# The start value of the score banks of a cross-attention kernel: a spread row copied in by ScalarE in place of a product with ones

## The chip, the cores and the metric

One core of one Trainium2 chip. The metric is the device time of one execution in microseconds; the median of the runs is given beside the time of the one execution that was profiled.

## What is computed

A transformer block in fp32: layer norm, self attention, layer norm, cross attention with a context, layer norm, a gated feed-forward part. Batch 8, 256 rows of 128, 16 heads of 64, a context of 1601 rows of 96. The cross attention is what matters here:

```
q = (x @ wq).reshape(B, Sq, 16, 64);  k = (cond @ wk)...;  v = (cond @ wv)...
attn = softmax(einsum('bqhd,bkhd->bhqk', q, k) * 64 ** -0.5)
out  = einsum('bhqk,bkhd->bqhd', attn, v).reshape(B, Sq, 1024) @ wo + bo
```

## The kernel before

Everything stays on the chip. The stages are the self attention (to about 350 us), the cross attention (to about 1745 us) and the feed-forward part. In the cross stage the work goes in 64 pairs of heads (8 batches, 8 pairs `hp` each; `pr.g` numbers them), 2 x 256 queries beside each other in the 512 columns of a PSUM bank. A pair has 13 tiles of 128 context rows. Each engine's order is written out by hand, tile step by tile step (`body` of each engine), and TensorE, ScalarE and VectorE run 3, 2 and 1 tiles ahead of the step's number (`LEAD_PE`, `LEAD_ACT`, `LEAD_DVE`); semaphores alone hold them together.

The scores are kept in three PSUM banks that take turns. A bank gets minus the maximum of each query once per pair; then tile t's products add the scores of tile t less those of tile t-3 that stood in the same bank. So only the first three tiles of a pair need a start value, and `scores` (L1607 to L1609) makes it by a product of a matrix of ones with the row of minus maxima, with `start=True`, which overwrites the bank; four products of 256 columns follow (L1614).

The row comes from the maxima: TensorE's products L1578 and VectorE's reductions (L1153, L1163) for the pair after next (`ahead` = 2) end about when the next pair begins. Then `row` on SyncE's queue (L513 to L528) gathers the 128 x 4 values of `negm` by four transfers of 128 single values into row 96 of `ct_hi`, block of 128 queries by block. Behind it on the same queue stand the kappa rows (`kap_rows`, L530 to L537, four transfers of 32 partitions each into `a_both` and `x_new`, which the score products read), at a batch's last pair also `load_end` and `d_rows`, and at its first pair, ahead of the row, the load of the next context (`load_context`).

ScalarE, per tile: two exponentials from the bank, one to `p_32` (L880), one rounded to `p_hi` (L881, which counts `exp_done`). In between: copies of kappa at steps 5 to 8, of the rest of the queries (`q_lo`, L831) at step 10, of the sum of values (`u_sb`, L873) when the pair's last value product (L1634) is done, and of the next queries (`q_hi`, L864) behind tile 2. VectorE takes p_lo = p - p_hi (L1172). TensorE adds the values by three products a tile (L1640, L1641, L1643).

Of the kernel before, what the change touches and what calls it, by code (L numbers as in the profile page):

```python
# [40 lines left out]
P = 128  # L41
# [75 lines left out]
def build(nc, x, ctx, w, out):  # L117
# [15 lines left out]
    with ExitStack() as stack:  # L133
# [6 lines left out]
        def sem(name):  # L140
            return stack.enter_context(nc.semaphore(name))
# [56 lines left out]
        def flat(t):  # L198
# [7 lines left out]
        dk_hi = flat(raw[:, 1:3]).bitcast(F32R)  # L206
        dk_lo = flat(w1[:])

        CT_A = 11
        ct32 = wt.rearrange("p a c d -> p (a c d)")[0:DC, SKP:SKP + CT_A * P]  # L210
        ct32_end = sb("ct32_end", [DC, (CT - CT_A) * P])
# [32 lines left out]
            sem(n) for n in ("wr_ready", "wr_done", "wk_done", "diff_done", "d_ready", "dhi_done", "dlo_done",  # L244
                             "kap_ready", "kap_done", "qr_ready", "qr_done"))
        c32_done, c32_diff = sem("c32_done"), sem("c32_diff")
        kap_in = [sem(f"kap_in{n}") for n in range(2)]
        d_in = [sem(f"d_in{n}") for n in range(4)]
        end_in = sem("end_in")
# [260 lines left out]
        def mrows(sp, st):  # L510
            s = S[st.name]

            def row(pr):  # L513

                if st is SELF:
                    sp.wait_ge(s["mx_read"], mx_count(st, pr) + st.mx_groups)
                elif not (isinstance(pr.g, int) and pr.g == 0):
                    sp.wait_ge(s["negm_ready"], pr.g)
                q = pr.hp % st.nq
                for j in range(4):  # L520
                    if st is CROSS and isinstance(pr.g, int) and pr.g == 0:

                        sp.wait_ge(s["quarter_ready"], j + 1)
                    if st is SELF:
                        dst = q_hi[AUG:AUG + 1, q, j * P:(j + 1) * P]
                    else:
                        dst = ct_hi[AUG:AUG + 1, pr.bs % 2, m_row(pr)][:, j * P:(j + 1) * P]
                    sp.dma_start(dst.bitcast(F32), negm[:, q, j:j + 1].bitcast(F32)).then_inc(s["mrow_in"][q], 16)  # L528

            def kap_rows(pr, n, parts=range(4)):  # L530

                sp.wait_ge(kap_done, 4 * pr.g + 2 * n + 2)
                if pr.g > 0:
                    sp.wait_ge(s["scores_ready"], (pr.g - 1) * CT + (7, CT)[n])
                for i in parts:
                    sp.dma_start(x_stat[i][DC:P, KAP_IN[n]].bitcast(F32),
                                 kap[QROWS * i:QROWS * i + QROWS, KAP_IN[n]].bitcast(F32)).then_inc(kap_in[n], 16)  # L537

            def d_rows(b, n, parts=(x_old, x_new)):

# [7 lines left out]
            def body(pr, last):  # L548
# [7 lines left out]
                if st is CROSS:  # L556
                    after = pr.next(1, last)
                    new = pr.hp == NP_ - 1 and not last
                    if after and pr.g > 0:
                        row(after)  # L560
                    if new:
                        load_end(sp, pr.b + 1, (pr.bs + 1) % 2)
                        d_rows(pr.b + 1, 0)
                        d_rows(pr.b + 1, 1)
                    if after:
                        kap_rows(after, 0)
                    if after and pr.g == 0:
# [226 lines left out]
        def _(act):  # L794
# [20 lines left out]
            def d_high(n, b, bank):  # L815
# [3 lines left out]
                act.wait_ge(d_ready, b * 4 + n + 1)  # L819
                copy(dk_hi[0:DC, dcols(n)], bank[0:DC, 0:dwidth(n)]).then_inc(dhi_done, 1)  # L820

            def kap_copy(pr, n, bank):

                act.wait_ge(kap_ready, 4 * pr.g + n + 1)
                copy(kap[:, dcols(n)], bank[:, 0:dwidth(n)]).then_inc(kap_done, 1)
# [40 lines left out]
            def attention(st):  # L866
# [17 lines left out]
                def body(pr, last):  # L884
                    steps, nxt = plan(st, pr, last)
                    for t in range(st.nt):
# [2 lines left out]
                        ahead = tile_ahead(st, pr, t, LEAD_ACT, last)  # L889
                        if ahead:  # L890
                            exponentials(*ahead)
                        for what, arg in steps[t]:
                            if what == "z":
                                z_parts(st, pr.b + 1, (pr.bs + 1) % 2, z_bank[st])
# [76 lines left out]
        def _(dve):  # L971
            v = nc.vector

            def d_low(n, b, bank):

                dve.wait_ge(dhi_done, b * 4 + n + 1)
                v.tensor_tensor(out=dk_lo[0:DC, dcols(n)], in0=bank[0:DC, 0:dwidth(n)],
                                in1=dk_hi[0:DC, dcols(n)].bitcast(F32), op=ALU.subtract).then_inc(dlo_done, 1)

            def context_copy(n, b, bank):  # L980

# [158 lines left out]
            def maxima(st, pr, groups, mx=None):  # L1140
                s, k = S[st.name], pr.hp % st.nq
                mx = mx or mx_banks[st]
                for n in groups:
                    dve.wait_ge(s["mx_ready"], mx_count(st, pr) + n + 1)
                    if n == 0:

                        dve.wait_ge(s["mrow_in"][k], count(pr.g // st.nq * 64))
# [17 lines left out]
            def attention(st):  # L1165
# [9 lines left out]
                def body(pr, last):  # L1175
                    steps, nxt = plan(st, pr, last)
                    for t in range(st.nt):
                        ahead = tile_ahead(st, pr, t, LEAD_DVE, last)
                        if ahead:
                            low_part(*ahead)  # L1180
                        for what, arg in steps[t]:
# [139 lines left out]
        def _(pe):  # L1321
# [260 lines left out]
            def attention(st):  # L1582
                s = S[st.name]

                def scores(pr, t):
                    kp, k = pr.bs % 2, pr.hp % st.nq
                    if t == 0:

                        pe.wait_ge(s["mrow_in"][k], (pr.g // st.nq + 1) * 64)
# [13 lines left out]
                    if pr.hp == 0:  # L1603
                        for n in range(4):
                            if t == DGROUPS[n][0]:
                                pe.wait_ge(d_in[n], 16 * D_DMAS * (pr.b + 1))
                    if t < NSB:  # L1607

                        mm(dst[:], ones0[:], ct_hi[:, kp, m_row(pr)], start=True, stop=False)  # L1609

                    for part, q in enumerate((q_hi, q_lo)):
                        for hh in range(PAIR):
                            h = slice(hh * SQ, hh * SQ + SQ)
                            ins = mm(dst[:, h], x_stat[2 * hh + part][:, c], q[:, k, h], start=False, stop=(part, hh) == (1, 1),  # L1614
                                     skip_group_check=t >= NSB)
                    ins.then_inc(s["scores_ready"], 1)

                def values(pr, t):
# [229 lines left out]
```

## Time and profile before

| | us |
|---|---|
| median of 3 runs | 1791.46 (1788.97 to 1793.9) |
| profiled execution, its time | 1791.98 |
| its span, first to last instruction | 1789.8 |

| engine | busy us | share |
|---|---|---|
| TensorE (PE) | 1768.4 | 99% |
| VectorE (DVE) | 1453.7 | 81% |
| ScalarE (ACT) | 1448.2 | 81% |
| GpSimd (POOL) | 441.0 | 25% |

The granted clock of TensorE is 1.00 of full speed over the whole span. How to read it: the shares are those of the whole span. A row of the timeline gives start, length, engine, line, operation, output and input; an idle time ahead of an instruction stands in brackets with what ended it. Lengths on one engine overlap, so what an instruction costs its engine is the step from its start to the next start.

### The profile page before, as it was taken

Reading aid. Unit: us, or ns where it says so; the run is one execution under the profiler, and the core shown is the slowest. Engines: PE = TensorE matmul, PEld = TensorE weight load, DVE = VectorE, ACT = ScalarE, POOL = GpSimd, SP = SyncE. Lnnn points to the kernel's source line nnn. Section 1 sums busy time; section 2 is a strip of 40 time slices with the busy share of each in tenths; the row PEclk is TensorE's granted clock in tenths of the full one; section 3 lists DMA queues with packets and bytes.
Section 4 is the critical chain, followed back from the end, with each engine's and each line's share of the span. In section 5 each row is a group of like instructions: output and inputs, shape, how many; then the busy total and the mean of one; then the engine's idle time right before and its main releaser. Section 6 shows DMA issues by size and latency. Waiting matters only on the chain.

```text
span 1789.8 us, 32265 instructions
## 1 busy us (share of the span) xinstructions
PE 1768.4 (99%) x10746; PEld 1532.0 (86%) x10746; DVE 1453.7 (81%) x2907; ACT 1448.2 (81%) x3164; POOL 441.0 (25%) x487
## 2 busy tenths in 40 slices
PE   8999999999999999999999999999999999999999
PEld 7888888878888888888888888888888888888877
DVE  6777777778888888888888888888888888888864
ACT  4778888868888887888888888888888888888883
POOL 1343333312230241024102421241223022301001
PEclk9999999999999999999999999999999999999999
DMA  5000010221123213212421141114111411131110
GB/s 131 1 2 2 9 34 2 39 52 40 39 70 86 45 40 86 66 41 47 100 52 40 39 112 40 39 42 120 40 40 43 116 40 40 40 98 39 40 39 24
DMA packets 137250, 90.16 MB, mean 50 GB/s; under 512 B 100160, under 2 KB 113344, under 8 KB 137088
## 3 DMA queue, kind: packets, MB, share of 16 engines
q1 hardware_dynamic: 136672, 87.98, 22.1%
q8 instruction: 88, 1.44, 0.3%
q14 instruction: 74, 0.61, 0.1%
q10 hardware_dynamic: 416, 0.13, 0.0%
HBM read 11.08 MB, written 1.05 MB: 7 GB/s over the span
## 4 chain that ended last, share of the span: by engine, by line
PE 92%; DMA 2%; SPq 2%; DVE 1%; ACT 1%; issue 1%; POOL 0%; ACTq 0%; DVEq 0%; POOLq 0%
PE bank L1614 21%; PE bank L1640 11%; PE bank L1643 11%; PE bank L1641 11%; PE bank L1578 10%; PE bank L1534 6%; PE bank L1609 3%; PE bank L1367 3%; PE bank L1574 2%; PE bank L1555 2%; PE bank L1557 2%; PE bank L1556 2%; PE bank L1595 2%; DMA x_new<-wt 2%; PE bank L1596 1%; PE bank L1597 1%
## 5 line engine op out<-in xcount | busy, mean ns | idle before, releaser
L1172 DVE TENSOR_TENSOR p_lo<-p,p_hi 128x512 fp32r<-128x512 f32 (+1 forms) x960 | 688.6, 718 | 11.1 <-ACT p_hi L881 10.3
L1153 DVE TENSOR_REDUCE mxp<-bank 128x1 f32<-128x400 f32 (+1 forms) x1024 | 560.6, 569 | 143.1 <-PE bank L1578 132.1
L880 ACT ACTIVATE p<-bank 128x512 f32<-128x512 f32 x960 | 587.9, 612 | 16.9 <-PE bank L1614 14.3
L881 ACT ACTIVATE p_hi<-bank 128x512 fp32r<-128x512 f32 x960 | 596.3, 621 | 0.0
L1578 PE MATMUL bank<-ct_hi,q_hi 96*128 96x400 f32 (+1 forms) x1024 | 320.0, 353 | 2.7 <-DVE mxp L1153 2.6
L745 POOL TENSOR_TENSOR o_sum<-o_sb,o_sum 128x256 f32<-128x256 f32 x112 | 89.3, 798 | 942.2 <-ACT o_sb L847 942.2
L1640 PE MATMUL bank<-p_hi,cn_hi 128*97 128x512 f32 x768 | 312.1, 406 | 0.4 <-ACT u_sb L796 0.4
L1643 PE MATMUL bank<-p_lo,cn_hi 128*97 128x512 f32 x768 | 302.8, 394 | 0.2 <-DVE p_lo L1172 0.2
L1641 PE MATMUL bank<-p_hi,cn_lo 128*97 128x512 f32 x768 | 301.7, 393 | 0.0
L1614 PE MATMUL bank<-q_lo,a_both 128*128 128x256 f32 x832 | 234.0, 281 | 0.0
L1614 PE MATMUL bank<-q_hi,x_new 128*128 128x256 f32 x832 | 233.8, 281 | 0.0
L1614 PE MATMUL bank<-q_hi,a_both 128*128 128x256 f32 x832 | 233.5, 281 | 0.0
L1614 PE MATMUL bank<-q_lo,x_new 128*128 128x256 f32 x832 | 233.4, 281 | 0.0
L1614 PEld LDWEIGHTS bank<-q_hi,a_both 128*128 128x128 f32 x832 | 156.8, 188 | 51.5
L1614 PEld LDWEIGHTS bank<-q_hi,x_new 128*128 128x128 f32 x832 | 157.0, 189 | 36.7
L1578 PEld LDWEIGHTS bank<-ct_hi,q_hi 96*128 96x128 f32 x1024 | 176.7, 189 | 7.4 <-DVE mxp L1153 5.3
L796 ACT ACTIVATE wt<-bank 128x512 fp32r<-128x512 f32 (+3 forms) x259 | 134.8, 520 | 55.5 <-PE bank L1367 45.9
L1643 PEld LDWEIGHTS bank<-p_lo,cn_hi 128*97 128x97 f32 x768 | 124.5, 162 | 53.7 <-DVE p_lo L1172 0.9
L847 ACT ACTIVATE o_sb<-bank,rden 128x128 f32<-128x128 f32 x512 | 145.8, 371 | 28.1 <-DVE rden L1094 22.6
L1614 PEld LDWEIGHTS bank<-q_lo,x_new 128*128 128x128 f32 x832 | 156.5, 188 | 0.0
L1614 PEld LDWEIGHTS bank<-q_lo,a_both 128*128 128x128 f32 x832 | 156.5, 188 | 0.0
L1137 DVE TENSOR_TENSOR q_lo<-bank,q_hi 128x512 fp32r<-128x512 f32 (+1 forms) x128 | 88.2, 689 | 83.9 <-ACT q_hi L796 83.7
(153 smaller groups left out, 2830.2 us busy)
## 6 DMA issues: line engine op xcount, KB each, us to landing
x_new<-wt SPq DMA_DIRECT2D x128, 112.0 KB, 2.2
a_both<-wt SPq DMA_DIRECT2D x128, 112.0 KB, 2.2
x_new<-wt SPq DMA_DIRECT2D x128, 96.0 KB, 2.1
a_both<-wt SPq DMA_DIRECT2D x128, 96.0 KB, 2.1
x_new<-raw SPq DMA_DIRECT2D x16, 384.0 KB, 5.2
a_both<-raw SPq DMA_DIRECT2D x16, 384.0 KB, 4.5
craw<-in_ctx SPq DMA_DIRECT2D x8, 576.0 KB
q_hi<-negm SPq DMA_DIRECT2D x256, 0.5 KB, 2.0
```

The costliest lines, as they stand in the source:

```text
L796: return nc.scalar.activation(dst, src, ACT.Copy)
L847: i = nc.scalar.activation(o_sb[:, hh, j, :], bank[:, j * (D + 2):j * (D + 2) + D], ACT.Copy, scale=rden[:, QT * hh + j:QT * hh + j + 1])
L880: nc.scalar.activation(p_32[0:kr, k, :], s_ps[bank][0:kr, :], ACT.Exp, scale=SCALE)
L881: nc.scalar.activation(p_hi[0:kr, k, :], s_ps[bank][0:kr, :], ACT.Exp, scale=SCALE).then_inc(s["exp_done"], 1)
L1153: v.tensor_reduce(mxp[:, k, n // 4, n % 4:n % 4 + 1], mx[n % len(mx)][:, 0:MXW[n % 4]], AX.X, ALU.max).then_inc(s["mx_read"], 1)
L1172: v.tensor_tensor(out=p_lo[0:kr, k, :], in0=p_32[0:kr, k, :], in1=p_hi[0:kr, k, :].bitcast(F32), op=ALU.subtract).then_inc(s["plo_done"], 1)
L1534: ins = mm(bank[:, j * (D + 2):(j + 1) * (D + 2)], u_sb[0:st.drows, hp % 2, c:c + P], bm[0:st.drows, h, :], start=True, stop=True)
L1578: ins = mm(mx[n % len(mx)][:, 0:xw], q_hi[0:DC, k, c:c + P], ct_hi[0:DC, kp, x0:x0 + xw], start=True, stop=True)
L1614: ins = mm(dst[:, h], x_stat[2 * hh + part][:, c], q[:, k, h], start=False, stop=(part, hh) == (1, 1), skip_group_check=t >= NSB)
L1640: mm(dst, vh, p_hi[0:kr, k, :], start=t == 0, stop=False)
L1641: mm(dst, vl, p_hi[0:kr, k, :], start=False, stop=False)
L1643: mm(dst, vh, p_lo[0:kr, k, :], start=False, stop=t == st.nt - 1).then_inc(s["pv_done"], 1)
```

## The change

From the third pair on (`PLAIN = 2`) the product with ones is left out. In its place:

- The row goes out in one transfer instead of four, 16 bytes from each of 128 partitions, so that it lies query by query (value 4c + j is query c of block j).
- Two more transfers on the same queue, each behind a wait for the one before, spread the row over the 128 partitions of one of two buffers (`mb`, the space of `zn_hi` and `zn_lo`, which only the self stage uses): `spread_row` into 16 partitions, `spread_rest` from these into the other 112.
- ScalarE copies the buffer into each of the three banks (`seed_scores`), reading with a step of four values so that the bank has it block by block. Each copy waits for the transfers (`mb_in`) and for the second exponential of the tile that held the bank last (`exp_done`).
- TensorE waits for the copy (`seeded`) in place of making the product; its four score products add to what is there.

```diff
+        def by_block(bank):
+            return bank[:].rearrange("p (j c) -> p j c", j=4)
+        def by_query(rows):
+            return rows.rearrange("p (c j) -> p j c", j=4)
...
+        SEED_BY = ('act', 'act', 'act')
...
+                if st is CROSS and pr.g >= PLAIN:
+                    dst = ct_hi[AUG:AUG + 1, pr.bs % 2, m_row(pr)]
+                    sp.dma_start(dst.bitcast(F32), negm[:, q, :].bitcast(F32)).then_inc(s["mrow_in"][q], 16)
+                    return
...
+            def spread_row(pr):
+                sp.wait_ge(s["mrow_in"][pr.hp % st.nq], rows_in(st, pr))
+                dst, first = mb[pr.g % 2], P // FAN
+                src = ct_hi[AUG:AUG + 1, pr.bs % 2, m_row(pr)].bitcast(F32).rearrange("p (o c) -> p o c", o=1).to_broadcast([1, first, W])
+                sp.dma_start(dst[0:first], src).then_inc(mb_first[pr.g % 2], 16)
+            def spread_rest(pr):
+                dst, first = mb[pr.g % 2], P // FAN
+                sp.wait_ge(mb_first[pr.g % 2], 16 * (pr.g // 2))
+                src = dst[0:first].rearrange("p (o c) -> p o c", o=1).to_broadcast([first, FAN - 1, W])
+                sp.dma_start(dst[first:P], src).then_inc(mb_in[pr.g % 2], 16)
...
+                    spread = after and after.g >= PLAIN
                     if new:
                         load_end(sp, pr.b + 1, (pr.bs + 1) % 2)
+                    if spread:
+                        spread_row(after)
+                    if new:
                         d_rows(pr.b + 1, 0)
                         d_rows(pr.b + 1, 1)
+                    if spread:
+                        spread_rest(after)
                     if after:
                         kap_rows(after, 0)
...
+            def seed_scores(pr, t):
+                act.wait_ge(mb_in[pr.g % 2], 16 * (pr.g // 2))
+                act.wait_ge(S["cross"]["exp_done"], pr.g * CT + t - NSB + 1)
+                copy(by_block(s_ps[CROSS.bank(pr.g, t)]), by_query(mb[pr.g % 2])).then_inc(seeded[t], 1)
...
+                        after = pr.next(1, last)
+                        if st is CROSS and after and after.g >= PLAIN:
+                            n = t + LEAD_ACT + NSB - CT
+                            if n >= 0 and n < NSB and SEED_BY[n] == "act":
+                                seed_scores(after, n)
...
-                    if t < NSB:
-
+                    if t < NSB and pr.g < PLAIN:
                         mm(dst[:], ones0[:], ct_hi[:, kp, m_row(pr)], start=True, stop=False)
+                    if t < NSB and pr.g >= PLAIN:
+
+                        pe.wait_ge(seeded[t], pr.g - PLAIN + 1)
```

ScalarE at the end of a pair, before: L880 and L881 are the exponentials of tiles 11, 12, 0 and 1, L796 the copies.

```order
L796 ACTIVATE wt<-bank 128x256 [waits kap_ready]
L880 ACTIVATE p<-bank 128x512 [waits cross_pv_done,cross_scores_ready]
L881 ACTIVATE p_hi<-bank 128x512
L880 ACTIVATE p<-bank 128x512 [waits cross_pv_done,cross_scores_ready]
L881 ACTIVATE p_hi<-bank 128x512
L796 ACTIVATE q_lo<-bank 32x256 [waits qr_ready]
L796 ACTIVATE q_lo<-bank 32x256
L880 ACTIVATE p<-bank 128x512 [waits cross_pv_done,cross_scores_ready]
L881 ACTIVATE p_hi<-bank 128x512
L880 ACTIVATE p<-bank 128x512 [waits cross_pv_done,cross_scores_ready]
L881 ACTIVATE p_hi<-bank 128x512
L796 ACTIVATE u_sb<-bank 97x512 [waits cross_out_ready,cross_pv_done]
```

The same place now, from the second exponential of tile 10 to the q_lo copies (L934, L935 are the exponentials, L844 the copies; zn_lo is the buffer of the spread row):

```order
L935 ACTIVATE p_hi<-bank 128x512
L844 ACTIVATE bank<-zn_lo 128x512 [waits cross_exp_done,mb_in1]
L844 ACTIVATE wt<-bank 128x256 [waits kap_ready]
L934 ACTIVATE p<-bank 128x512 [waits cross_pv_done,cross_scores_ready]
L935 ACTIVATE p_hi<-bank 128x512
L844 ACTIVATE bank<-zn_lo 128x512 [waits cross_exp_done,mb_in1]
L934 ACTIVATE p<-bank 128x512 [waits cross_pv_done,cross_scores_ready]
L935 ACTIVATE p_hi<-bank 128x512
L844 ACTIVATE bank<-zn_lo 128x512 [waits cross_exp_done,mb_in1]
L844 ACTIVATE q_lo<-bank 32x256 [waits qr_ready]
L844 ACTIVATE q_lo<-bank 32x256
```

Three copies have come in, each behind the exponentials of tiles 10, 11 and 12, all of them ahead of the q_lo copies.

TensorE at the second tile of a pair, before:

```order
L1609 MATMUL bank<-ct_hi,ones 128x512 [waits cross_exp_done]
L1614 MATMUL bank<-q_hi,a_both 128x256
L1614 MATMUL bank<-q_hi,x_new 128x256
L1614 MATMUL bank<-q_lo,a_both 128x256
L1614 MATMUL bank<-q_lo,x_new 128x256
```

The same place now (L1686 are the score products):

```order
L1686 MATMUL bank<-q_hi,a_both 128x256 [waits seeded1,cross_exp_done]
L1686 MATMUL bank<-q_hi,x_new 128x256
L1686 MATMUL bank<-q_lo,a_both 128x256
L1686 MATMUL bank<-q_lo,x_new 128x256
```

The product with ones is gone and its wait stands on the first score product, with the copy's semaphore beside it. SyncE's queue after a pair's kappa rows, now (L546 is the row, L572 and L579 the two spread transfers, L564 the kappa rows; before, four transfers of the row stood where the first three rows stand):

```order
L546 DMA ct_hi<-negm 1x128x4 [waits cross_negm_ready]
L572 DMA zn_lo<-ct_hi 16x1x512 [waits cross_mrow_in1]
L579 DMA zn_lo<-zn_lo 112x1x512 [waits mb_first1]
L564 DMA a_both<-wt 32x896 [waits cross_scores_ready,kap_done]
L564 DMA a_both<-wt 32x896
L564 DMA x_new<-wt 32x896 x2
```

The kappa rows stand behind two waits for landings that were not there.

## Rows read from the trace of the kernel before

**Rows 1.** The page: busy time of the engines; the chain that ended last.

```profile
PE 1768.4 (99%) x10746; PEld 1532.0 (86%) x10746; DVE 1453.7 (81%) x2907; ACT 1448.2 (81%) x3164; POOL 441.0 (25%) x487
...
PE 92%; DMA 2%; SPq 2%; DVE 1%; ACT 1%; issue 1%; POOL 0%; ACTq 0%; DVEq 0%; POOLq 0%
```

**Rows 2.** Line 1609: lengths (min/median/max ns); what ended the idle time before it.

```profile
L1609 PE MATMUL bank<-ct_hi,ones x192: 391/400/502, 361.4 to 1728.3; 97*128 97x512 f32 x192
...
  DMA x_new<-wt: 6.4, 9
```

**Rows 3.** Timeline of TensorE at the end of one pair: start us, us, instruction.

```profile
1038.85 0.40 PE L1609 MATMUL bank<-ct_hi,ones 97*128 97x512 f32 x1
1039.09 0.29 PE L1614 MATMUL bank<-q_hi,a_both 128*128 128x256 f32 x1
...
1040.57 0.40 PE L1609 MATMUL bank<-ct_hi,ones 97*128 97x512 f32 x1
...
1042.15 0.39 PE L1609 MATMUL bank<-ct_hi,ones 97*128 97x512 f32 x1
...
1043.45 0.39 PE L1634 MATMUL bank<-p_lo,cn_end 67*97 67x512 f32 x1
...
1046.04 0.41 PE L1578 MATMUL bank<-ct_hi,q_hi 96*128 96x402 f32 x1
```

**Rows 4.** Timeline of ScalarE at the end of the same pair.

```profile
1036.21 0.61 ACT L881 ACTIVATE p_hi<-bank 128x512 fp32r<-128x512 f32 x1
...
1038.43 0.63 ACT L881 ACTIVATE p_hi<-bank 128x512 fp32r<-128x512 f32 x1
1040.07 0.76 ACT L796 ACTIVATE q_lo<-bank 32x256 fp32r<-32x256 f32 x2 [1.01 <-PE bank L1379]
...
1042.30 0.62 ACT L881 ACTIVATE p_hi<-bank 128x512 fp32r<-128x512 f32 x1
1043.89 0.60 ACT L796 ACTIVATE u_sb<-bank 97x512 f32<-97x512 f32 x1 [0.97 <-PE bank L1634]
1044.38 0.59 ACT L880 ACTIVATE p<-bank 128x512 f32<-128x512 f32 x1
...
1045.33 0.61 ACT L796 ACTIVATE q_hi<-bank 128x512 fp32r<-128x512 f32 x1
```

**Rows 5.** Timeline of ScalarE in the self stage: copies from PSUM and from SBUF.

```profile
142.51 0.43 ACT L796 ACTIVATE zt_hi<-bank 128x256 fp32r<-128x256 f32 x1
142.78 0.47 ACT L796 ACTIVATE zn_hi<-z 128x256 fp32r<-128x256 f32 x1
143.08 0.65 ACT L796 ACTIVATE u_sb<-bank 128x512 f32<-128x512 f32 x1
```

**Rows 6.** Timeline of VectorE in the pair before that one.

```profile
1015.19 1.04 DVE L1172 TENSOR_TENSOR p_lo<-p,p_hi 128x512 fp32r<-128x512 f32 x1
...
1017.13 0.68 DVE L1172 TENSOR_TENSOR p_lo<-p,p_hi 128x512 fp32r<-128x512 f32 x1
...
1021.97 1.06 DVE L1153 TENSOR_REDUCE mxp<-bank 128x1 f32<-128x400 f32 x2 [0.41 <-PE bank L1578]
1023.06 0.17 DVE L1163 TENSOR_REDUCE negm<-mxp 128x4 fp32r<-128x16 f32 x1
```

**Rows 7.** Timeline of GpSimd beside it.

```profile
1015.65 1.06 POOL L681 TENSOR_TENSOR raw<-ct_end,zeros 96x256 fp32r<-96x256 f32 x1
```

**Rows 8.** Timeline of SyncE's queue: the row's four transfers.

```profile
1023.25 2.45 SPq L528 DMA_DIRECT2D ct_hi<-negm  x4
```

**Rows 9.** DMA issues: output, input, count, KB each, median us to landing.

```profile
x_new<-wt SPq DMA_DIRECT2D x128, 112.0 KB, 2.2
...
x_new<-raw SPq DMA_DIRECT2D x16, 384.0 KB, 5.2
...
ct_hi<-negm SPq DMA_DIRECT2D x256, 0.5 KB, 2.0
```

**Rows 10.** Waits over the whole span: us in total, times, longest us.

```profile
DVE q_lo L1137 <- ACT q_hi L796: 83.7, 114, 1.7
```

More of the change, by code:

```diff
@@ L207, in build, with rows_in @@
         dk_lo = flat(w1[:])
+        mb = [t.rearrange("p a q c -> p (a q c)").bitcast(F32) for t in (zn_hi, zn_lo)]
+        FAN = 8
+        def by_block(bank):
+            return bank[:].rearrange("p (j c) -> p j c", j=4)
+        def by_query(rows):
+            return rows.rearrange("p (c j) -> p j c", j=4)
+        def rows_in(st, pr):
+            if st is SELF:
+                return (pr.g // st.nq + 1) * 64
+            return (pr.g // st.nq + 1) * 16 + (48 if pr.g % st.nq < PLAIN else 0)
+        PLAIN = 2
+        SEED_BY = ('act', 'act', 'act')
+        SEED_STEP = {0: 9, 1: 10, 2: 11}
         CT_A = 11
@@ L246, in build @@
         c32_done, c32_diff = sem("c32_done"), sem("c32_diff")
+        seeded = [sem(f"seeded{t}") for t in range(NSB)]
+        mb_in = [sem(f"mb_in{k}") for k in range(2)]
+        mb_first = [sem(f"mb_first{k}") for k in range(2)]
         kap_in = [sem(f"kap_in{n}") for n in range(2)]
@@ L978, in d_low, with seed_scores @@
                                 in1=dk_hi[0:DC, dcols(n)].bitcast(F32), op=ALU.subtract).then_inc(dlo_done, 1)
+            def seed_scores(pr, t):
+                dve.wait_ge(mb_in[pr.g % 2], 16 * (pr.g // 2))
+                dve.wait_ge(S["cross"]["exp_done"], pr.g * CT + t - NSB + 1)
+                v.tensor_copy(by_block(s_ps[CROSS.bank(pr.g, t)]), by_query(mb[pr.g % 2])).then_inc(seeded[t], 1)
             def context_copy(n, b, bank):
@@ L1145, in maxima @@
                     if n == 0:
-                        dve.wait_ge(s["mrow_in"][k], count(pr.g // st.nq * 64))
+                        dve.wait_ge(s["mrow_in"][k], count(pr.g // st.nq * 64) if st is SELF or pr.g < st.nq else rows_in(st, pr) - 16)
                     if st is SELF:
@@ L1178, in body @@
                         ahead = tile_ahead(st, pr, t, LEAD_DVE, last)
+                        after = pr.next(1, last)
+                        if st is CROSS and after and after.g >= PLAIN:
+                            for n in range(NSB):
+                                if t == SEED_STEP[n] and SEED_BY[n] == "dve":
+                                    seed_scores(after, n)
                         if ahead:
@@ L1587, in scores @@
                     if t == 0:
-                        pe.wait_ge(s["mrow_in"][k], (pr.g // st.nq + 1) * 64)
+                        pe.wait_ge(s["mrow_in"][k], rows_in(st, pr))
                         pe.wait_ge(s["qlo_done"], pr.g + 1)
@@ L1614, in scores @@
                             ins = mm(dst[:, h], x_stat[2 * hh + part][:, c], q[:, k, h], start=False, stop=(part, hh) == (1, 1),
-                                     skip_group_check=t >= NSB)
+                                     skip_group_check=t >= NSB or pr.g >= PLAIN)
                     ins.then_inc(s["scores_ready"], 1)
```

## The prediction, made before the changed kernel was run

> **What bounds the kernel now.** I read the page first. TensorE is busy for 99% of the span and the chain that ended last runs through it for 92% [rows 1]. So whatever is taken out of TensorE's queue shortens the kernel, unless TensorE then waits for something that it did not wait for before. ScalarE and VectorE stand at 81% each, which says nothing about the places where TensorE depends on them; those have to be found in the timelines.
>
> The second view is the line of the ones product: 192 of them, three for each of the 64 pairs of heads of the cross stage [rows 2]. Their shown length of 400 ns is not their cost, since products overlap. The cost is the step to the next product: the ones product at 1038.85 is followed by the first score product at 1039.09, so it holds TensorE for 0.24 us [rows 3].
>
> The third view is ScalarE around the end of a pair [rows 4]. It works in bursts: an exponential every 0.48 us without a gap, and then two waits. One is ahead of the q_lo copies (until TensorE has made the product of L1379), one ahead of the u_sb copy (until the last value product, L1634, is done). These two waits are the only room that the three new copies have, since they come right before them in ScalarE's order.
>
> **The change, part by part.**
>
> *Taken out.* 62 of the 64 pairs lose three ones products: 186 times 0.235 us (0.23 to 0.24) is 43.7 us, all of it on TensorE's path. A pair loses 0.705 us; one product of it (0.235 us) stands ahead of the L1379 product, all three ahead of L1634.
>
> *Added on ScalarE: three copies per pair.* The order of the new kernel puts one behind the exponentials of tile 10, one behind tile 11, one behind tile 12. Each waits for `exp_done` of the tile just ahead of it, that is, for ScalarE's own previous instruction to end. What one such copy adds to ScalarE's time is worked out in three steps.
> - The wait for its own end: the second exponential of tile 10 starts at 1036.21 and takes 0.61 us, while an unwaiting instruction could have started 0.48 us after it [rows 4]. So 0.13 us is lost, and a semaphore from an engine to itself adds about 0.03 us (VectorE: 1021.97 + 1.06 = 1023.03, next start 1023.06 [rows 6]). Sum 0.16 us.
> - The copy itself: a 512-wide copy from PSUM that starts fresh holds ScalarE for 0.49 us (1043.89 to 1044.38 [rows 4]).
> - Its source is in SBUF: the 256-wide copy of zn_hi from SBUF holds ScalarE for 0.30 us, the one of zt_hi from PSUM for 0.27 us [rows 5], so 0.03 us more.
>
> Sum: 0.16 + 0.49 + 0.03, about 0.69 us a copy, 2.07 us a pair. Two things in it no row shows: that the copy writes PSUM, and that it reads every fourth value (the row is kept in the order query by query, the bank wants it block by block). Bounds: from below 0.48 us, if neither the wait nor the source costs anything; from above 1.05 us, if the strided read is served as slowly as VectorE's read of the same 512 values beside GpSimd: its p_lo takes 1.04 us beside GpSimd's L681 and 0.68 us without it, 0.36 us more [rows 6, 7]. I take 0.69, since zn_hi is the nearest row: same engine, same function, SBUF source.
>
> On this source the Trainium skill ("VectorE: DVE Perf Modes", section on the TRN2 errata) says that ScalarE pays a fixed 224 cycles from SBUF against 172 from PSUM. As an estimate from that page this is 0.04 us a copy at 1.2 GHz in place of the row's 0.03; by it the forecast would be some 2 us later.
>
> *The room for them.* Before: after the last exponential of tile 12 (1038.43) ScalarE could go on at 1038.91 and starts q_lo at 1040.07, so 1.16 us are free; after the last exponential ahead of u_sb (1042.30) it could go on at 1042.78 and starts u_sb at 1043.89, so 1.11 us [rows 4]. Sum 2.27 us. TensorE now reaches L1634 0.705 us earlier against the start of this stretch, so 1.565 us stay. What ScalarE is late at u_sb, TensorE pays almost one for one: behind u_sb stand two exponentials and the q_hi copy, which ends at 1045.33 + 0.61 = 1045.94, and TensorE's first maximum product needs q_hi and starts at 1046.04 [rows 3, 4]. Less the semaphore, 0.05 us is spare there. Room in all: 1.615 us.
>
> *What comes back.* 2.07 - 1.615 = 0.455 us a pair. In 9 pairs TensorE waits for the kappa rows (6.4 us in all, 0.7 us each) ahead of the first ones product [rows 2]; that wait stays, and gives ScalarE the same time, so these pairs pay nothing. 53 times 0.455 is 24.1 us.
>
> *Hidden parts.* TensorE needs the seeded banks later than they are ready: seed 0 is written from 1036.86 to about 1037.5, its first reader is at 1038.85; by the same steps the second is some 0.9 us early and the third 0.6 us (readers at 1040.57 and 1042.15, less the products taken out ahead of them [rows 3]). The row's DMA is one in place of four (the four take 2.45 us of SP's queue [rows 8]), the two spread transfers add two issues behind it. SP then waits for two landings, with the kappa rows queued behind; those wait for ScalarE's copy in the middle of the pair anyway. Landing: 1023.25 + 2.0 for the row + 2.2 for the first transfer + 3 to 5.2 for the rest (bounded by the 384 KB one) [rows 8, 9] is 1030 to 1033, against 1036.8 where seed 0 wants it. If that cover of 4 us were gone, each microsecond late would cost 62. VectorE gets the exponentials of tiles 0 and 1 of the next pair some 1.2 us later (2.07 less the q_lo room of 1.16, plus 0.235), and catches up where it waits for q_hi today, 83.7 us in 114 waits [rows 10]; no term.
>
> *Sum.* 1791.98 us (the profiled execution) - 43.7 + 24.1 = 1772.4. The median of the runs before is 0.5 us below the profiled one: **1772 us**, 1.1% faster.
>
> **The rivals.**
>
> *A. The copies are hidden whole.* If a copy adds no more than 1.615 / 3 = 0.54 us, nothing comes back: 1791.5 - 43.7 = 1748 us. For it: a copy into PSUM may be shorter than one into SBUF. Against: the wait for ScalarE's own end is in the order, and alone brings 0.49 to 0.65 us.
>
> *B. The strided read is slow (slower than before).* The three copies read 4-byte values 16 bytes apart. The mechanism needs only a little: at (1.615 + 0.705) / 3 = 0.77 us a copy the gain is gone, and this is 0.08 us above my value. At the upper bound of 1.05 us a pair pays 3.15 - 1.615 = 1.535 us in 53 pairs and 0.835 us in the 9: 81.4 + 7.5 - 43.7 = 45 us more, 1837 us. For it: VectorE's row shows that the same 512 values from SBUF can take 1.5 times as long [rows 6]. Against: no row of this case shows a stride to cost anything, and the cause there was another engine.
>
> The Trainium skill ("Advanced Engine Details and Errata", section SBUF Cachelines) says that SBUF has lines of 16 bytes, that at least two hits on a line are needed to absorb the latency, and that a new line at each access is penalised. With one value of each line that is rival B; no run here shows it yet. If each value took twice its time, an estimate by the 0.83 ns a value of "ScalarE: Activation LUTs" gives 0.43 us more a copy, 1.12 us, and some 1850 us.
>
> *C. The transfers land late.* ScalarE then stands at seed 0 with everything behind it. Against: 4 to 6 us are spare. For: at a batch's first pair the row lies behind the load of the next context, at its last one the second transfer lies behind two large ones (`d_rows`). It decides from 4 us more than the landings above; one microsecond late in every pair gives 1772 + 62 = 1834 us, in the 14 pairs named 1786.
>
> **How the numbers follow.** Forecast (0.56 to 0.74 us a copy; 1757 to 1786 us): 0.39. A: 0.11. No change that can be measured (0.75 to 0.80 us a copy, 1786 to 1797 us): 0.08; 0.3% is about what a measurement of this kernel can tell from none. B: 0.38. C: 0.04. So faster 0.50, same 0.08, slower 0.42. The likeliest case's own range is 1757 to 1786. The range goes from 1750, which leaves out half of A, to 1848, which leaves out the worst quarter of B and half of C.
>
> **What the profile will show.** The copies' line on ScalarE: about 0.62 us each and 0.52 us to the next start speaks for the forecast, 0.9 us or more for B. The wait of u_sb for L1634 (0.97 us at 1043.89 [rows 4]) should be gone, and TensorE should show a gap ahead of the first maximum product or first value product of each pair: 0.4 to 0.5 us for the forecast, 1.5 us for B, none for A. For C the gap ahead of the copies ends on the transfers. I would be wrong if TensorE's gaps stand elsewhere, as ahead of the first three score products, or if the period of a pair falls by much other than 0.25 us.

## The result, and the profile after

| | us |
|---|---|
| changed kernel, median of 4 runs | 1881.03 (1880.77 to 1881.58) |
| kernel before on the same chip, 4 runs | 1791.64 |
| ratio | 1.0503, 95% interval 1.0486 to 1.0519 |
| span of the profiled execution | 1879.3 |

The changed kernel is 5% slower: 89 us, where 20 us less were forecast. The granted clock is 1.00 as before, so nothing of it is TensorE's clock.

The page of the changed kernel, its busy times and its chain by engine, beside [rows 1]:

```profile
PE 1796.1 (96%) x10560; PEld 1485.5 (79%) x10560; DVE 1453.4 (77%) x2907; ACT 1644.9 (88%) x3350; POOL 440.7 (23%) x487
...
PE 60%; ACT 24%; issue 11%; DMA 2%; SPq 1%; DVE 1%; ACTq 0%; DVEq 0%
```

ScalarE is busy for 197 us more than before (1448.2), and the chain that ended last (the work followed back from the last instruction) runs through TensorE for 60% in place of 92%. The 24% on ScalarE tell that TensorE now waits for it. The groups of instructions by shape (busy us, mean ns of one, idle us ahead and what ended it) tell what fills ScalarE and where the waits stand:

```profile
L1686 PE MATMUL bank<-q_hi,a_both 128*128 128x256 f32 x832 | 249.3, 300 | 60.9 <-ACT bank L844 40.8 <-ACT p_hi L935 15.0 <-DMA x_new<-wt 4.0
...
L1686 PEld LDWEIGHTS bank<-q_hi,a_both 128*128 128x128 f32 x832 | 156.0, 187 | 188.4 <-issue 101.0 <-ACT p_hi L935 42.5
...
L844 ACT ACTIVATE bank<-zn_lo 128x512 f32<-128x512 f32 x93 | 101.7, 1093 | 8.8 <-ACT p_hi L935 0.4
L844 ACT ACTIVATE bank<-zn_hi 128x512 f32<-128x512 f32 x93 | 101.7, 1093 | 10.6 <-DMA zn_hi<-zn_hi 1.8 <-ACT p_hi L935 0.7
...
L844 ACT ACTIVATE u_sb<-bank 97x512 f32<-97x512 f32 x64 | 39.7, 620 | 3.4 <-PE bank L1706 3.4
```

Three things are to be seen. One copy takes 1093 ns, and there are 186 of them. The wait of u_sb for the last value product (L1706 now, L1634 in [rows 4]) is gone, 3.4 us in all. And TensorE stands idle ahead of the first score product of a tile (L1686; L1614 before), 40.8 us of it until a copy ended, and its weight load ahead of that product for 188.4 us (51.5 before, with 25.9 ahead of the ones products). The copies themselves wait only 1.8 us for a transfer.

ScalarE at the end of one pair (start, length), the place of [rows 4]; zn_lo is the buffer of the spread row:

```profile
1079.81 0.60 ACT L935 ACTIVATE p_hi<-bank 128x512 fp32r<-128x512 f32 x1
1080.51 1.09 ACT L844 ACTIVATE bank<-zn_lo 128x512 f32<-128x512 f32 x1
1081.54 0.36 ACT L844 ACTIVATE wt<-bank 128x256 fp32r<-128x256 f32 x1
...
1082.28 0.60 ACT L935 ACTIVATE p_hi<-bank 128x512 fp32r<-128x512 f32 x1
1082.97 1.10 ACT L844 ACTIVATE bank<-zn_lo 128x512 f32<-128x512 f32 x1
1084.00 0.59 ACT L934 ACTIVATE p<-bank 128x512 f32<-128x512 f32 x1
1084.47 0.60 ACT L935 ACTIVATE p_hi<-bank 128x512 fp32r<-128x512 f32 x1
1085.16 1.09 ACT L844 ACTIVATE bank<-zn_lo 128x512 f32<-128x512 f32 x1
1086.28 0.76 ACT L844 ACTIVATE q_lo<-bank 32x256 fp32r<-32x256 f32 x2
...
1088.99 0.62 ACT L844 ACTIVATE u_sb<-bank 97x512 f32<-97x512 f32 x1
```

What a copy adds is the time from where ScalarE could have gone on (0.48 us after the exponential's start) to the next start: 1081.54 - 1080.29 = 1.25, 1084.00 - 1082.76 = 1.24, 1086.28 - 1084.95 = 1.33, in all 3.82 us a pair. Of the first, 0.22 is the wait for its own end and 1.03 the copy. The forecast was 0.69 and 2.07.

TensorE in the same pair, the products at both sides of each gap:

```profile
1083.66 0.39 PE L1715 MATMUL bank<-p_lo,cn_hi 128*97 128x512 f32 x1
1084.21 0.36 PE L1686 MATMUL bank<-q_hi,a_both 128*128 128x256 f32 x1 [0.16 <-ACT bank L844]
...
1085.40 0.40 PE L1715 MATMUL bank<-p_lo,cn_hi 128*97 128x512 f32 x1
1086.39 0.36 PE L1686 MATMUL bank<-q_hi,a_both 128*128 128x256 f32 x1 [0.59 <-ACT bank L844]
...
1087.54 0.39 PE L1706 MATMUL bank<-p_lo,cn_end 67*97 67x512 f32 x1
1088.19 0.38 PE L1686 MATMUL bank<-q_hi,a_both 128*128 128x256 f32 x1 [0.27 <-ACT p_hi L935]
...
1089.35 0.28 PE L1627 MATMUL bank<-zt_lo,a_hi 128*128 128x256 f32 x1
1089.66 0.48 PE L1712 MATMUL bank<-p_hi,cn_hi 128*97 128x512 f32 x1
...
1090.78 0.28 PE L1686 MATMUL bank<-q_lo,x_new 128*128 128x256 f32 x1
1091.12 0.45 PE L1648 MATMUL bank<-ct_hi,q_hi 96*128 96x402 f32 x1
```

Without a gap a value product is followed after 0.23 us and a score product after 0.12. So TensorE loses 0.32, 0.76, 0.42, 0.19 and 0.22 us, 1.9 us in this pair. Each product that starts behind a gap also holds TensorE some 0.1 us longer than one that does not (the first score product of 1084.21 is followed after 0.20 us, at 1084.41), 0.4 us for the five. Together this is the 2.3 us by which the pair (22.83 us) is longer than one in the kernel without copies below (20.52). The largest gaps stand ahead of the scores of tiles 1 and 2, which wait for their own copies (the copy of 1085.16 ends at 1086.25, the product starts at 1086.39), not only at the pair's end, where ScalarE's lateness was to be paid.

The forecast's theory for the experiments: the end of a pair is set by ScalarE, which has about 1.6 us of room, and TensorE pays what goes beyond it. To be told apart: whether the copy is long because of its step of 16 bytes, because it writes a PSUM bank, or because it waits for its neighbour; and whether transfers or products have a part in it.

### The profile page after: what moved, and what is told of

The parts are those of the page before. It is cut to its first block, busy times and chain, and to the rows that moved or that the text cites. A ratio compares the mean times of both kernels' runs of the same rounds, so it can differ in the third digit from the quotient of the medians.

```text
span 1879.3 us, 32382 instructions
## 1 busy us (share of the span) xinstructions
PE 1796.1 (96%) x10560; PEld 1485.5 (79%) x10560; DVE 1453.4 (77%) x2907; ACT 1644.9 (88%) x3350; POOL 440.7 (23%) x487
## 3 DMA queue, kind: packets, MB, share of 16 engines
HBM read 11.08 MB, written 1.05 MB: 6 GB/s over the span
## 4 chain that ended last, share of the span: by engine, by line
PE 60%; ACT 24%; issue 11%; DMA 2%; SPq 1%; DVE 1%; ACTq 0%; DVEq 0%
PE bank L1686 11%; ACT p_hi L935 9%; ACT p L934 9%; PE bank L1712 7%; PE bank L1648 7%; PE bank L1715 7%; PE bank L1713 7%; PE bank L1604 6%; PE bank L1437 2%; PE bank L1644 2%; ACT q_hi L844 2%; PE bank L1665 2%; PE bank L1666 1%; PE bank L1667 1%; ACT u_sb L844 1%
## 5 line engine op out<-in xcount | busy, mean ns | idle before, releaser
L934 ACT ACTIVATE p<-bank 128x512 f32<-128x512 f32 x960 | 595.2, 620 | 14.5 <-PE bank L1686 10.9
L935 ACT ACTIVATE p_hi<-bank 128x512 fp32r<-128x512 f32 x960 | 602.7, 628 | 0.0
L1712 PE MATMUL bank<-p_hi,cn_hi 128*97 128x512 f32 x768 | 317.0, 413 | 4.2 <-ACT u_sb L844 2.9
L1686 PE MATMUL bank<-q_hi,a_both 128*128 128x256 f32 x832 | 249.3, 300 | 60.9 <-ACT bank L844 40.8
L1686 PEld LDWEIGHTS bank<-q_hi,a_both 128*128 128x128 f32 x832 | 156.0, 187 | 188.4 <-issue 101.0
L1686 PE MATMUL bank<-q_hi,x_new 128*128 128x256 f32 x832 | 234.0, 281 | 0.0
L1686 PE MATMUL bank<-q_lo,a_both 128*128 128x256 f32 x832 | 233.9, 281 | 0.0
L1686 PE MATMUL bank<-q_lo,x_new 128*128 128x256 f32 x832 | 233.5, 281 | 0.0
L844 ACT ACTIVATE wt<-bank 128x512 fp32r<-128x512 f32 (+3 forms) x259 | 133.9, 517 | 57.9 <-PE bank L1437 45.5
L1686 PEld LDWEIGHTS bank<-q_hi,x_new 128*128 128x128 f32 x832 | 156.5, 188 | 26.7
L1686 PEld LDWEIGHTS bank<-q_lo,a_both 128*128 128x128 f32 x832 | 156.7, 188 | 0.0
L1686 PEld LDWEIGHTS bank<-q_lo,x_new 128*128 128x128 f32 x832 | 156.4, 188 | 0.0
L1712 PEld LDWEIGHTS bank<-p_hi,cn_hi 128*97 128x97 f32 x768 | 125.7, 164 | 20.6 <-ACT u_sb L844 16.9
```

Of the source, the lines that this page charges most:

```text
L844: return nc.scalar.activation(dst, src, ACT.Copy)
L934: nc.scalar.activation(p_32[0:kr, k, :], s_ps[bank][0:kr, :], ACT.Exp, scale=SCALE)
L935: nc.scalar.activation(p_hi[0:kr, k, :], s_ps[bank][0:kr, :], ACT.Exp, scale=SCALE).then_inc(s["exp_done"], 1)
L1712: mm(dst, vh, p_hi[0:kr, k, :], start=t == 0, stop=False)
```

## The experiments

**The step, by itself.** Each copy reads with another step; the pattern of what is read no longer fits the queries, so a bank starts with the values of other queries.

```diff
-copy(by_block(s_ps[...]), by_query(mb[pr.g % 2]))
+k = (1, 2, 8)[t]
+copy(s_ps[...][:].rearrange("p (j c) -> p j c", j=k), mb[pr.g % 2].rearrange("p (c j) -> p j c", j=k))
```

> The three copies read with steps of 4, 8 and 32 bytes in place of 16 (so the start values stand at wrong queries; everything else is computed). If a read needs two values of a 16-byte line to run at full rate: 0.62, 0.62 and 1.09 us. If the length grows with the step: 0.62, about 0.8 and over 1.3 us. If the step is not it: three times 1.09 us.

1830.13 us in one run. ScalarE's timeline of that kernel, steps of 4, 8 and 32 bytes:

```profile
1055.71 0.60 ACT L844 ACTIVATE bank<-zn_lo 128x512 f32<-128x512 f32 x1
...
1057.68 0.65 ACT L844 ACTIVATE bank<-zn_lo 128x512 f32<-128x512 f32 x1
...
1059.42 1.21 ACT L844 ACTIVATE bank<-zn_lo 128x512 f32<-128x512 f32 x1
```

The same 512 values, engine, function, source and target: 0.60, 0.65 and 1.21 us, with 1.09 for the 16 bytes of the changed kernel. The first of the three expectations comes nearest, though 1.21 us was in none. The step is the cause, and the jump lies between 8 and 16 bytes. Another step also cuts the 512 values into another number of runs (1, 2, 4 and 8), but that is not it: the last kernel below reads four runs with a step of 8 bytes, as the changed kernel does with 16, and takes 0.64 us. Writing a PSUM bank does not lengthen the copy: 0.60 is also what the u_sb copy out of PSUM takes [rows 4]. From start to start the copy in a row takes 0.54 us (1055.71 to 1056.25) where u_sb takes 0.49; whether source or target makes that difference is not separated here.

**The changed kernel with that one step taken out.** The row stays in one transfer, the copies read in a row, so the banks start with the values of other queries.

```diff
-return rows.rearrange("p (c j) -> p j c", j=4)
+return rows.rearrange("p (j c) -> p j c", j=4)
```

> The changed kernel with one edit: the copies read 512 values in a row (the start values stand at other queries). The four transfers of the block-ordered row are not there, so the late pairs at a batch's end should be gone. By the room: three copies of 0.76 to 0.82 us are 2.33 us, return 0.82 us against 0.705 us saved: 1790 to 1800 us. If the late pairs come from something else than the row's four transfers: 1812 to 1818 us again.

1792.01 us (10 runs, 1789.84 to 1793.73), ratio to the kernel before 1.0009 (0.9999 to 1.0019). The 89 us are gone, and no gain is left. ScalarE's timeline of it:

```profile
1040.53 0.60 ACT L935 ACTIVATE p_hi<-bank 128x512 fp32r<-128x512 f32 x1
1041.22 0.60 ACT L844 ACTIVATE bank<-zn_lo 128x512 f32<-128x512 f32 x1
1041.76 0.58 ACT L934 ACTIVATE p<-bank 128x512 f32<-128x512 f32 x1
1042.24 0.59 ACT L935 ACTIVATE p_hi<-bank 128x512 fp32r<-128x512 f32 x1
1042.92 0.60 ACT L844 ACTIVATE bank<-zn_lo 128x512 f32<-128x512 f32 x1
1043.55 0.76 ACT L844 ACTIVATE q_lo<-bank 32x256 fp32r<-32x256 f32 x2
```

A copy in a row adds 0.75 us (1041.76 - 1041.01), of which 0.21 is again the wait and 0.54 the copy; the last of a pair adds 0.83, as q_lo starts only behind its end. Together 2.33 us.

**The product kept beside the copies.** Copies and transfers stay as in the changed kernel, the three products come back ahead of the scores and overwrite what was copied.

```diff
-if t < NSB and pr.g < PLAIN:
+if t < NSB and pr.g >= PLAIN:
+    pe.wait_ge(seeded[t], pr.g - PLAIN + 1)
+if t < NSB:
     mm(dst[:], ones0[:], ct_hi[:, kp, m_row(pr)], start=True, stop=False)
...
```

> As the changed kernel, copies and transfers and all, but TensorE makes the product with ones again, over the copied value (in the row's order, so the start values stand at wrong queries). If ScalarE's chain now sets the end of a pair, the 186 products fit into TensorE's gaps: 1881 to 1892 us. If TensorE still sets it: 43.7 us more than the changed kernel, 1925 us.

1881.11 us in one run, the time of the changed kernel (1881.03). TensorE makes 186 products more and a pair is no longer: from one u_sb copy of 97 rows to the next in ScalarE's timeline, it takes 22.79 us (1065.38 to 1088.17) against 22.83 (1066.16 to 1088.99). The products lie in the gaps. So in the changed kernel ScalarE sets the pace of a pair, and the 43.7 us that were taken off TensorE buy nothing.

**Neither copies nor products.** The transfers stay; the first score product overwrites the bank, so the scores have no start value.

```diff
-if n >= 0 and n < NSB and SEED_BY[n] == "act":
+if False:
...
-pe.wait_ge(seeded[t], pr.g - PLAIN + 1)
+pass
...
-ins = mm(dst[:, h], ..., q[:, k, h], start=False, ...)
+ins = mm(dst[:, h], ..., q[:, k, h], start=t < NSB and pr.g >= PLAIN and (part, hh) == (0, 0), ...)
```

> Neither copies nor products: the three transfers stay, TensorE starts the bank with its first score product (so the start value is left out and some scores add wrongly). If the products cost 0.235 us each on TensorE's path and the transfers nothing: 1791 - 43.7 = 1747 us. If the transfers delay the kappa rows: 1755 us or more, with TensorE's wait for them over the 6.4 us of before.

1748.4 us in one run beside 1790.27: 41.9 us less, where 186 products at 0.235 us make 43.7. The price of the product holds, and the three transfers cost little: the 1.8 us between the two numbers are less than one run can tell from nothing (runs of the kernel before spread over 2 to 5 us). A pair takes 20.52 us (1065.44 to 1085.96), against 21.28 before (1022.61 to 1043.89): this is TensorE's own pace.

**Each copy one tile later.** Behind the next tile's exponentials the copy no longer stands right behind the instruction that it waits for.

```diff
-n = t + LEAD_ACT + NSB - CT
+n = t + LEAD_ACT + NSB - CT - 1
```

> Each copy stands one tile later on ScalarE, so that the exponential it waits for ended long before; the step of 16 bytes stays. If the wait for its own last instruction costs what the gap shows (0.2 us a copy): 62 x 0.6 = 37 us less than the changed kernel, about 1844 us. If TensorE then waits for the later copies in its place: no gain or slower than 1881 us.

1894.87 us in one run, 14 us above the changed kernel. Two rows of ScalarE's timeline, and one of the waits of the whole span (us, times, longest):

```profile
1085.33 0.60 ACT L935 ACTIVATE p_hi<-bank 128x512 fp32r<-128x512 f32 x1
1085.81 1.12 ACT L844 ACTIVATE bank<-zn_lo 128x512 f32<-128x512 f32 x1
```
```profile
PE bank L1686 <- ACT bank L844: 106.9, 166, 1.3
```

The wait for its own end is indeed gone (0.48 us from start to start), but TensorE waits 106.9 us for copies in place of 40.8. The 0.22 us are not to be had this way: a bank that is copied a tile later is wanted before it is ready.

**The row in bank order, by its transfers.** The row goes out in four transfers as before the change, block by block, and the copies read in a row; nothing is left out. What the waits count is fitted to four transfers.

```diff
-if st is CROSS and pr.g >= PLAIN:
+if False:
     dst = ct_hi[AUG:AUG + 1, pr.bs % 2, m_row(pr)]
     sp.dma_start(dst.bitcast(F32), negm[:, q, :].bitcast(F32))...
...
-return rows.rearrange("p (c j) -> p j c", j=4)
+return rows.rearrange("p (j c) -> p j c", j=4)
```

> The row goes out block by block in four transfers as before the change, so the three copies read 512 values in a row; all else as in the changed kernel. If the step of 16 bytes is what makes the copy slow: about 0.62 us a copy in place of 1.09, TensorE pays some 0.5 us a pair, 1775 to 1790 us. If any copy from SBUF into PSUM is that slow: 1.09 us a copy and 1880 us as now.

1817.7 us (1816.06 to 1818.88), ratio 1.0153 (1.0136 to 1.017): far better than the changed kernel, but 26 us above the same copies behind one transfer (1792.01). The expectation missed. Its waits tell why:

```profile
PE bank L1684 <- DMA x_new<-wt: 25.0, 16, 2.8
...
ACT bank L842 <- DMA zn_hi<-zn_hi: 16.3, 8, 2.9
...
ACT bank L842 <- DMA zn_lo<-zn_lo: 5.4, 5, 1.7
```

The four issues take 2.45 us of SyncE's queue in place of one issue [rows 8], and what stands behind them in the queue, the spread transfers and the kappa rows, comes up to 2.9 us late. With one transfer the same three waits are 4.5, 0.9 and 0 us; the wait for kappa rows was 6.4 us before [rows 2]. The loss stands in few places: 13 of the 63 steps from one u_sb copy to the next, mostly at the end and the start of a batch, are 0.7 to 4.1 us longer than in the kernel with one transfer, 25 us together. In three of them part of it is TensorE's clock: behind waits for kappa rows of 2.35, 2.12 and 2.79 us, which end at 547, 899 and 1424 us, the granted clock falls to 0.78 and 0.88 (545 to 555 us), 0.94 and 0.72 (895 to 905) and 0.66 (1425 to 1430), and is 1.00 again in the 5 us that follow. In the first of these stretches a value product holds TensorE for 0.42 us in place of 0.23 (548.90 to 549.32), so it ran at 1.2 GHz there and not at 2.4. Behind two other waits, of 2.35 and 2.22 us, the clock stays at 1.00. By these shares an estimated 1.7 us go in each of the three, some 5 of the 26 us. This is the third rival's mechanism: it was not at work in the change, but it is three issues away.

**Fewer copies on ScalarE.** Two kernels on top of the one that reads in a row (banks start with the values of other queries): in the first, tile 2 keeps its product; in the second, VectorE makes the copy of tile 1.

```diff
-SEED_BY = ('act', 'act', 'act')
+SEED_BY = ('act', 'act', 'pe')      (first)
+SEED_BY = ('act', 'dve', 'act')     (second)
```

> Row in one transfer as in the change, copies read it in a row (the start values stand at other queries), and only tiles 0 and 1 get a copy; tile 2 keeps the product. By the room (2.27 less 0.47 us): two copies of 0.76 us, 1.5 us, fit, nothing comes back, 62 x 0.47 = 29 us faster: 1760 to 1766 us. If the copies cost TensorE by something else than their time on ScalarE: about 1791 us or slower.

> As e7, but the copy for tile 1 is made by VectorE at its step 10, where it waits for TensorE today. By the room: two copies on ScalarE, 1.55 us, against 1.51 us, 62 x 0.65 = 40 us faster: 1750 to 1757 us. If VectorE has no such room, its maxima come late and TensorE waits there: 1770 us or more.

1760.26 us, ratio 0.9836 (0.9821 to 0.985), and 1754.5 us, ratio 0.98 (0.9786 to 0.9815). Two copies of about 0.75 us fit into the room of a pair, a third does not. On VectorE the third is nearly free: 1754.5 us is 6 above the kernel without copies (1748.4).

**VectorE and the step.** The changed kernel with only that division, all copies reading every fourth value; nothing is left out.

> The changed kernel with the copy of tile 1 on VectorE, all three copies still reading with a step of 16 bytes. If the step is slow for any engine that reads that row, VectorE's copy takes about 1.1 to 1.2 us in place of 0.68; if it is a matter of ScalarE, 0.68 again. The time by the room of a pair: two copies of 1.25 on ScalarE are 2.5 us, 1.0 over the room of 1.51, of which the three products give back 0.705, so 0.3 us a pair more than before: 1808; with the wait of VectorE's later work behind a slow copy up to 1825. It falls if the time is under 1790 or over 1840.

1807.37 us, ratio 1.0093 (1.0076 to 1.011). By shape, VectorE's copy in a row (the second kernel above), and with the step:

```profile
L1043 DVE COPY bank<-zn_hi 128x512 f32<-128x512 f32 x31 | 21.2, 683 | 0.4 <-ACT p_hi L935 0.3
```
```profile
L1043 DVE COPY bank<-zn_hi 128x512 f32<-128x512 f32 x31 | 33.2, 1072 | 4.5 <-ACT p_hi L935 4.2
```

0.68 and 1.07 us: VectorE pays for the step as ScalarE does. The room foretells the time: two copies on ScalarE are 2.5 us, 1.0 more than 1.51 (worked out below), and a pair takes 21.60 us (1031.70 to 1053.30), 1.08 above TensorE's own 20.52.

**The step moved to TensorE.** The maximum products take their queries with a step of four, so the row of one transfer lies in bank order and every copy reads in a row; the copy of tile 1 is VectorE's, and nothing is left out.

```diff
-ins = mm(mx[n % len(mx)][:, 0:xw], q_hi[0:DC, k, c:c + P], ...)
+sl = slice(n // 4, W, 4) if pr.g >= PLAIN else slice(c, c + P)
+ins = mm(mx[n % len(mx)][:, 0:xw], q_hi[0:DC, k, sl], ...)
```

> The maximum products of the pairs that use a row take their queries with a step of four, so that the row lands in the order of the score banks and every copy reads it in a row; the copies of tiles 0 and 2 are on ScalarE, that of tile 1 on VectorE, as in e8_two_and_vector, and nothing of the computation is left out. If TensorE's weight load does not pay for a step of 16 bytes, the time is that of e8_two_and_vector: 1754.5, between 1752 and 1758. If a load with that step takes as many times longer as ScalarE's copy does (1.09 against 0.60), its 0.188 us become 0.34, still just under the 0.35 of the product beside it: 0 to 20 us more, 1755 to 1775. A row on the weight loads of the maximum products tells.

1835.82 us, ratio 1.0255 (1.0239 to 1.027), above the upper end of what was expected. The weight loads and products of the maxima, in the kernel with VectorE's copy (1754.5) and in this one:

```profile
L1648 PE MATMUL bank<-ct_hi,q_hi 96*128 96x400 f32 x768 | 229.2, 351 | 1.4 <-DVE mxp L1218 1.3
L1648 PEld LDWEIGHTS bank<-ct_hi,q_hi 96*128 96x128 f32 x1024 | 177.4, 188 | 12.6 <-DVE mxp L1218 5.8 <-ACT q_hi L844 1.9
```
```profile
L1649 PE MATMUL bank<-ct_hi,q_hi 96*128 96x400 f32 x768 | 294.4, 436 | 1.3 <-DVE mxp L1218 1.3
L1649 PEld LDWEIGHTS bank<-ct_hi,q_hi 96*128 96x128 f32 x1024 | 292.9, 310 | 5.9 <-DVE mxp L1218 4.5
```

The load went from 188 to 310 ns, about as foretold, but it did not stay hidden: each product is 85 ns longer, 768 times, which is 65 us, and the 256 products of 402 columns (369 ns there, 476 here) add 27: 92 us of length for 81 us of time. The expectation compared the load with the product's length of 0.35 us, but lengths overlap. What counts is how long the products beside the load hold TensorE:

```profile
1062.33 0.28 PE L1687 MATMUL bank<-q_lo,x_new 128*128 128x256 f32 x1
1062.45 0.46 PE L1649 MATMUL bank<-ct_hi,q_hi 96*128 96x402 f32 x1
1062.74 0.28 PE L1449 MATMUL bank<-zt_hi,wq_r 128*64 128x256 f32 x1
```

The load of that maximum product starts with the score product at 1062.33, which is followed after 0.12 us, and the maximum product itself is followed after 0.29 us; in the kernel with VectorE's copy it is followed after 0.18 (1062.34 to 1062.52). So 0.11 of the 0.12 us more that this load takes comes through; over the 992 loads of 62 pairs the 81 us are 0.08 each. The step costs on all three engines that were tried. With the copies divided like this it costs 81 us on TensorE and 53 on ScalarE and VectorE (1807.37 against 1754.5).

**Half the step.** The row goes out in two transfers, each with 8 bytes from 128 partitions, and is read with a step of 8 bytes; tile 1 is copied by VectorE. Nothing is left out, and what the waits count is fitted to two transfers.

```diff
-sp.dma_start(dst.bitcast(F32), negm[:, q, :].bitcast(F32))...
+for a in range(2):
+    half = dst[:, a * SQ:(a + 1) * SQ]
+    sp.dma_start(half.bitcast(F32), negm[:, q, 2 * a:2 * a + 2].bitcast(F32))...
...
-return rows.rearrange("p (c j) -> p j c", j=4)
+return rows.rearrange("p (a c j) -> p a j c", a=2, j=2)
```

> Nothing of the computation is left out. The row goes out in two transfers, two blocks of queries each (8 bytes from each of 128 partitions), so that the copies read it with a step of 8 bytes in place of 16; tiles 0 and 2 are copied by ScalarE, tile 1 by VectorE. By the copies' times at 8 bytes (0.65 us against 0.60 in e2_steps) ScalarE pays about 0.05 us a copy more than in e8_two_and_vector, which stays inside the room of a pair, and VectorE's copy should be near its 0.68. The second issue puts the spread transfers 0.6 us later, a third of what e1_block_row's three more did. Expected 1753 to 1762. It falls if VectorE's copy is near 1.07 at 8 bytes too (then towards 1770), or if the copies of a batch's last pair wait for the transfers as in e1_block_row (8 waits of 3 us: 1770 to 1780).

1760.64 us (5 runs, 1759.07 to 1763.32), ratio 0.9841 (0.9828 to 0.9855): of the kernels that leave nothing out this is the fastest, 29 us under the kernel before and 120 under the changed one. By shape:

```profile
L846 ACT ACTIVATE bank<-zn_hi 128x512 f32<-128x512 f32 x62 | 39.6, 638 | 11.1 <-DMA zn_hi<-zn_hi 6.0
...
L1045 DVE COPY bank<-zn_hi 128x512 f32<-128x512 f32 x31 | 21.2, 684 | 1.8 <-ACT p_hi L937 1.7
```

ScalarE's copy takes 0.64 us, VectorE pays nothing for 8 bytes, and the second issue costs some waits for the transfer (6.0 us; 2.3 with one). What is left to TensorE's own pace (1748.4) is 12 us.

## Why the prediction was wrong, point by point

- **The step that failed: the size of a copy on ScalarE.** It was taken as 0.16 + 0.49 + 0.03, about 0.69 us (these add to 0.68), by "zn_hi is the nearest row: same engine, same function, SBUF source". It is 1.25 to 1.33 us. Of the first copy's 0.57 us of difference, 0.49 is the step of 16 bytes (1.03 against 0.54 from start to start), 0.06 the wait for its own end (0.22 against 0.16: the copy starts 0.10 us after the exponential's end, not 0.03, a figure taken from VectorE), 0.02 the copy in a row (0.54 against 0.52). The text named the step among the things that no row shows, and then took the row that lacks it. Both ends were kept, but the upper one, 1.05 us, came from another engine beside GpSimd [rows 6, 7] and was no bound at all.
- **The second rival is what happened**, dearer than its own price (1837 us). With the measured 3.82 us a pair in the forecast's own sum, 53 pairs pay 3.82 - 1.615 = 2.205 and 9 pairs 1.505, together 130.4, and 1791.98 - 43.7 + 130.4 = 1878.7 us, 2.3 under what was measured. So the form of the sum fits the time, and the term that was off is the copy. With the 2.33 us of the copies in a row the same sum gives 1786 against 1792.
- The rule that spoke for that rival agrees with the runs: the Trainium skill ("Advanced Engine Details and Errata", SBUF Cachelines) asks for two hits on a line of 16 bytes. Reading two values of a line (8-byte step) a copy takes 0.65 us, one value (16) 1.09. The estimate made from it ahead of the run, a doubled time for each value and 1.12 us a copy, was nearer than the row's 0.69, and still low against 1.25.
- **The price of the product (0.235 us) was right**: without copies the kernel takes 41.9 us less, 43.7 were worked out, and the median pair 20.54 us in place of 21.23, 0.69 less where 0.705 were worked out. It lay on TensorE's path before; in the changed kernel it does not, as the kernel that kept both shows.
- **The room (1.615 us a pair) was right to about 0.1 us.** Copies in a row bring 2.33 us, and a pair with them takes 21.30 (1067.32 to 1088.62), 0.78 above TensorE's own 20.52, so 1.55 us are hidden. The changed kernel hides 3.82 - (22.83 - 20.52) = 1.51. These are single pairs; the medians of the 63 pairs of each run, 20.54, 21.33 and 22.79 us, give 1.54 and 1.57.
- **Where TensorE pays was wrong in part.** The lateness was to come through u_sb and q_hi to the first maximum product, and gaps ahead of the first three score products, or a period that does not fall by about 0.25 us, were named as signs of being wrong. Both signs came: the period rose by 1.55 us (21.28 to 22.83). That gap is there, 0.22 us, with 0.19 ahead of the first value product; but 1.1 of the 1.9 us stand ahead of the scores of tiles 1 and 2. The second and third copies were put 0.9 and 0.6 us early; with 0.57 us more for each copy the second is 0.2 us late (2 x 0.57 - 0.9) and the third 1.1 (3 x 0.57 - 0.6). Measured are 0.32 ahead of tile 1 and 1.08 by tile 2. That the sum still gives the time is then to be expected, as what TensorE loses early it need not lose again at the end; this is argued, and no run takes the two apart.
- **The transfers** land in time as worked out: the last one starts 4.6 us after the row's (1067.24 to 1071.88 for the pair shown) and takes a median of 3.9 us, 8.5 in all, where 7.2 to 9.4 were worked out. The copies wait for them three times, 1.8 us, so the third rival did not happen. That one issue more or less decides over it was not seen: three more bring 26 us.
- **The first rival** (the copies hidden whole, 1748 us) asked for 0.54 us a copy with its wait; even read in a row it is 0.75.

Left open: why a copy with a step of 32 bytes takes 0.12 us more than one with 16, since only one kernel has it, and whether all three copies on VectorE would do better, which was not tried. The kernel with 32 bytes also reads 8 runs of 64 values in place of 4 runs of 128, so its 0.12 us need not be the step's.

## What to carry to other kernels

Ask of each new operand not only which engine, source and size it has, but in what step it is read, and look for a row with that very step; if there is none, the nearest row is not a price, and the outer bound has to come from a mechanism of its own. A layout that saves issues in a transfer is paid for by every reader behind it: here one transfer in place of four made each of the three copies of a pair 0.49 us longer, and half the step with one issue more was the better trade. Where an engine has 1.5 us of room in a pair, count how many of the new instructions fit, and give the rest to an engine that waits anyway. And where an engine's instructions overlap, hold a new cost against the time from start to start, not against the length of what runs beside it.

## What was not expected of the hardware

- Reading 512 fp32 values from SBUF, ScalarE takes 0.60, 0.65, 1.09 and 1.21 us at steps of 4, 8, 16 and 32 bytes; VectorE takes 0.68 at 4 and at 8, 1.07 at 16.
- TensorE's weight load of 128 columns goes from 188 to 310 ns at 16 bytes, and the product becomes 85 ns longer: the load is shorter than the product's length (351 ns), but longer than the 0.12 to 0.18 us that the products beside it hold TensorE.
- A copy of ScalarE that waits for the exponential right ahead of it starts 0.10 us after that one's end, and loses 0.21 us against one that does not wait.
